# Six small matmuls of ones in each batch-layer's pause of TensorE, and three ScalarE operations in later slots

## The edit

PE gets six matmuls of the 128x128 tile of ones with itself behind slot 15 of every batch-layer but the last. They write the bank `R_STAGE`, whose content is then no longer needed, and wait for the copy of dt that reads it. On ScalarE the gate's first exponential goes from slot 11 to slot 14, the gate's logarithm from 13 to 15, the gate's last exponential from slot 15 to slot 1 of the next batch-layer (at the end of the sequence it stays), and the copy of dt from slot 12 to slot 13, ahead of the logarithm of the convolution's gate.

```diff
@@ scalar engine, loop over slots @@
                         rows_copy(T + 1)
+                    if s == 1 and T:
+                        gate_sigmoid(T - 1)
                     if s == 1 and tail and (T + 1) % BATCH == 0:
                         diagonal((T + 1) // BATCH)
...
                         conv_exp(T + 2, s // 11)
+                    if s == 13 and tail:
+                        dt_copy(T + 1)
                     if s in (9, 13) and head:
                         conv_log(T + 2, s // 13)
...
                         gate_relu(T)
-                    if s == 11:
+                    if s == 14:
                         gate_exp(T)
-                    if s == 12 and tail:
-                        dt_copy(T + 1)
-                    if s == 13:
+                    if s == 15:
                         gate_log(T)
-                    if s == 15:
+                    if s == 15 and not tail:
                         gate_sigmoid(T)
@@ tensor engine @@
-            def warm(count):
+            def warm(count, bank_=DA1_BANK):
                 for i in range(count):
-                    mm(psum[:, DA1_BANK, 0:128], ones[:, :], ones[:, :], start=True, stop=True)
+                    mm(psum[:, bank_, 0:128], ones[:, :], ones[:, :], start=True, stop=True)
...
                         sum_y(T, (5, 7, 8, 11, 12, 14).index(s))
+                    if s == 15 and tail:
+                        pe.wait_ge(S["dtc_ready"], T + 2)
+                        warm(6, R_STAGE)
                     if T == STEPS - 1:
                         last_step(s)
```

## The program it belongs to

```python
def mamba_block(x, ip_w, cw, cb, xp_w, dtp_w, dtp_b, A_log, Dp, op_w):
    xi, z = jnp.split(jnp.einsum("bsd,ed->bse", x, ip_w), 2, axis=-1)
    conv = jax.lax.conv_general_dilated(xi.transpose(0, 2, 1), cw[:, None, :], (1,),
                                        [(DC_ - 1, 0)], feature_group_count=DI_) + cb[:, None]
    xi = silu(conv.transpose(0, 2, 1))
    dt, Bm, Cm = jnp.split(jnp.einsum("bse,fe->bsf", xi, xp_w), [DR_, DR_ + DS_], axis=-1)
    dt = softplus(jnp.einsum("bsr,er->bse", dt, dtp_w) + dtp_b)
    dA = jnp.exp(dt[..., None] * -jnp.exp(A_log))
    dBu = dt[..., None] * Bm[:, :, None, :] * xi[..., None]
    # h = dA * h + dBu over the tokens;  y = sum over the 16 states of h * C
    y = (y + xi * Dp) * silu(z)
    return jnp.einsum("bse,de->bsd", y, op_w)
for l in range(4):
    h = h + mamba_block(rmsnorm(h, norm_w[l]), ...)
```

## Where the time went without the edit

| | before |
|---|---|
| median of three runs | 923.88 us |
| the profiled execution: its own time | 927.71 us |
| its span in the profile | 925.9 us |
| mean granted clock of TensorE | 0.927 |
| busy: PE, VectorE, ScalarE, GpSimd | 791.5, 754.2, 641.0, 584.3 us |
| 138 to 551 us (eleven batch-layers): PE, VectorE, ScalarE, GpSimd busy of 413 us | 347.5, 384.7, 329.0, 385.1 us |
| granted clock in 331 to 333 us, 333 to 335 us, 337 to 339 us, 339 to 341 us | 1.00, 0.81, 0.83, 1.00 |

### Its profile

The page is one execution under the profiler, slowest core; times in us unless marked ns, Lnnn a source line. Parts: engine busy times, 40 slices in busy tenths (PEclk is TensorE's granted clock), DMA queues, the critical chain, the costliest instruction groups (busy, mean ns, idle before and its releaser), DMA issues.

```text
span 925.9 us, 10960 instructions
## 1 busy us (share of the span) xinstructions
PE 791.5 (85%) x3184; PEld 520.2 (56%) x3184; DVE 754.2 (81%) x1111; ACT 641.0 (69%) x1408; POOL 584.3 (63%) x306
## 2 busy tenths in 40 slices
PE   8588888888888888978887877677999998979978
PEld 6255555555554555545555555455666665569843
DVE  1499998988999989999899999984887776757623
ACT  4697888777878778787887787663666675634423
POOL 2199999999999999999998888983000000014300
PEclk9589999998998999999989898789999999999979
DMA  3578274253452633435425335200000000000000
GB/s 113 229 273 285 72 251 140 90 172 129 163 173 95 228 115 120 172 102 187 150 80 202 121 141 180 95 0 1 1 1 1 0 1 1 1 0 1 0 1 23
DMA packets 16093, 95.11 MB, mean 103 GB/s; under 512 B 3204, under 2 KB 5608, under 8 KB 7848
## 3 DMA queue, kind: packets, MB, share of 16 engines
q1 hardware_dynamic: 16040, 94.49, 29.5%
HBM read 93.30 MB, written 1.18 MB: 102 GB/s over the span
## 4 chain that ended last, share of the span: by engine, by line
PE 44%; DVE 25%; issue 11%; ACT 5%; POOL 1%; DVEq 0%; POOLq 0%; ACTq 0%
PE psum L1524 10%; DVE hs L1234 8%; DVE psum L1252 5%; PE psum L1475 4%; DVE hs L1242 4%; PE psum L723 3%; PE psum L300 3%; PE psum L694 3%; PE psum L716 3%; PE psum L705 3%; PE psum L1490 2%; PE psum L1506 2%; PE psum L294 2%; PE psum L809 2%; PE psum L867 2%
## 5 line engine op out<-in xcount | busy, mean ns | idle before, releaser
L1419 POOL TENSOR_TENSOR hc<-hs,bc 128x1280 f32<-128x1280 f32 (+1 forms) x128 | 354.6, 2770 | 42.5 <-issue 23.0
L1524 PE MATMUL psum<-hc,ident 128*128 128x320 f32 (+1 forms) x1024 | 305.2, 451 | 12.7 <-POOL hc L1419 12.7
L1524 PEld LDWEIGHTS psum<-hc,ident 128*128 128x128 f32 x1024 | 206.9, 206 | 108.9 <-issue 28.6
L1242 DVE TENSOR_TENSOR_SCAN hs<-psum,drive 128x320 f32<-128x320 f32 x256 | 207.0, 809 | 13.7 <-ACT psum L965 11.1
L1407 POOL TENSOR_TENSOR drive<-uu,bc 128x640 f32<-128x640 f32 x128 | 198.4, 1550 | 17.9 <-DVE uu L1290 17.9
L1234 DVE TENSOR_TENSOR_SCAN hs<-drive,psum 128x640 f32<-128x640 f32 x128 | 188.1, 1470 | 0.1
L965 ACT ACTIVATE psum<-dt,nega 128x320 f32<-128x320 f32 x256 | 134.7, 526 | 74.2 <-DVE hs L1242 74.1
L1475 PE MATMUL psum<-hn,wtap 128*128 128x320 f32 x256 | 95.0, 526 | 38.9 <-DVE xi L1268 37.4
L975 ACT ACTIVATE drive<-dt,nega 128x319 f32<-128x319 f32 x256 | 127.7, 546 | 0.0
L408 POOL COPY dt<-hs 128x256 f32<-128x256 f32 (+1 forms) x8 | 3.1, 398 | 182.6 <-DVE hc L377 170.1
L1252 DVE TENSOR_TENSOR psum<-psum,bc 128x640 f32<-128x640 f32 x128 | 103.3, 807 | 0.1
(11 more groups left out here) (153 smaller groups left out, 1156.5 us busy)
## 6 DMA issues: line engine op xcount, KB each, us to landing
bc<-x_scratch SPq DMA_DIRECT2D x64, 1280.0 KB, 6.4
wtap<-w_taps SPq DMA_DIRECT2D x4, 512.0 KB, 6.8
win<-w_in SPq DMA_DIRECT2D x4, 256.0 KB, 5.9
wq<-w_q SPq DMA_DIRECT2D x2, 512.0 KB, 8.7
x_scratch<-xd SPq DMA_DIRECT2D x16, 40.0 KB, 1.5
wout<-w_out SPq DMA_DIRECT2D x4, 128.0 KB, 6.0
wk<-w_k SPq DMA_DIRECT2D x1, 512.0 KB, 8.2
wv<-w_v SPq DMA_DIRECT2D x1, 512.0 KB, 9.0
```

Source lines behind the costliest of these rows:

```text
L1242: V.tensor_tensor_scan(hs[:, 1, idx % OUTS, :], bank(DA1_BANK), dbu1[:, s % NBUF, :], 0.0, ALU.mult, ALU.add).then_inc(S["scan1_done"], 1)
L1419: pool.tensor_tensor(hc[:, :, slot_of(T, p), lo:], hs[:, :, slot_of(T, p), lo:], c_s, ALU.mult)\
L1524: i = mm(bank(Y_BANK + hf, lo), ident[:, :], hc[:, hf, slot_of(T, p).start + k, lo:], start=False, stop=p == SPAIRS - 1 and k == PAIR - 1)
```

## Forecast, written ahead of the run

VectorE's fixed chain of scans, stopping for PE's y sum and ScalarE's exponentials, was taken to set the pace. Stops of 25.2 + 11.1 = 36.3 us, less about 9, leave 27: 923.9 - 27 = 897 us, range 889 to 911.

## Timing with the edit

New time over old: 0.9753, so faster.

The changed kernel takes 901.53 us (900.6 to 902.14) beside 923.98 us (923.53 to 924.48) of the kernel before: the ratio is 0.9753, 95% interval 0.9741 to 0.9766, or 22.45 us less. The traces differ by more, 925.9 against 900.3 us of span, as the profiled execution of before lay above its median.

What follows compares the result with a forecast made beforehand.

Steps and rivals of the forecast that it cites:

- The stop at the gate product comes from the clock, and some 1.5 us of small matmuls keep it up at no cost on the path: PE before the x projection: twelve 128-column records, some 1.5 us, keep the clock up; its fall costs 1.65 us before the gate product.
- ScalarE's new slots remove two stops of 0.4 us a batch-layer; if only the clock stays as it was, the time is about 915 us: ScalarE: gate exponential (0.82 us) and dt copy (0.68 us), put behind awaited exponentials, give back about 0.8 us a batch-layer.
- 36.3 us of stops, less 9 us for the prologue and GpSimd: VectorE's stops, 25.2 us at the gate product plus 11.1 us for ScalarE, less about 9 us, leave 27 us of gain.
- GpSimd will hold up a faster VectorE now and then: GpSimd, busy 385.1 of 413 us, delays VectorE at times; covered, with stops in the prologue, by the deduction of about 9 us.

## Afterwards

### Why the prediction was right, and which terms were mis-sized

The main cause of the gain: in the kernel before, PE paused for 2.1 to 2.4 us ahead of the x projection in ten of the first twelve batch-layers, TensorE's granted clock then fell to its lower level (0.50, which is 1.2 GHz), eight matmul records on the way to VectorE's gate product took 3.4 to 4.1 instead of 2.42 us, and VectorE, the engine that sets the pace, stood still for 1.7 to 2.0 us. In the changed kernel no such fall comes behind that pause in any batch-layer that has the matmuls; VectorE's stops at the gate product fell from 25.2 to 4.6 us in the traces, which is most of the gain. The measured time fell from 923.98 to 901.53 us, against 897 us predicted with a range of 889 to 911.

Point by point:

- *The stop at the gate product comes from the clock, and some 1.5 us of small matmuls keep it up at no cost on the path.* Right in the changed kernel and, without the other part, in the first three layers. They took 1.50 us. Put in alone they brought 905.86 us (ratio 0.9804, 0.9734 to 0.9873), and three instead of six brought 908.17 us (0.9823, 0.9789 to 0.9858). With either of the two one fall of the clock was left, in the fourth layer, behind 2.19 and 2.86 us of remaining pause. The Trainium skill, "TensorE: Matmul & The Clock Gate", Part 1, says that the array's clock is passed at full or at half rate by how busy PE has been recently; the trace agrees, with a granted clock of 0.50 behind the pause of 2.36 us and 1.00 in the same place of the same batch-layer once the matmuls filled the pause.
- *ScalarE's new slots remove two stops of 0.4 us a batch-layer; if only the clock stays as it was, the time is about 915 us.* The mechanism was right (the stops for ScalarE fell from 11.1 to 4.2 us, the rest mostly in the prologue) but the step of pricing it apart from the clock failed. With ScalarE's order alone the kernel took 906.53 us (ratio 0.9797, 0.9738 to 0.9857), a gain of some 2% where the prediction had about 1%. The two stops stood between PE's last work and the xi that PE waits for, and PE's pause was 2.36 to 2.40 us. Without them it was 1.29 to 1.47 us wherever the convolution had been slow, no fall followed, and the gate stops went from 13 to 7. Each part alone gives some 2% and both together 2.5%: they are in the main two ways to shorten one pause, not two terms of a sum. The stops at the gate product fell by 18.3 us with the matmuls alone and by 11.9 us with ScalarE's order alone, but by 20.6 us with both.
- *36.3 us of stops, less 9 us for the prologue and GpSimd.* The term of 9 us was mis-sized. What the change cannot reach is already 8.8 us: 4.6 us at the gate of the last batch-layer, which has no extra matmuls, and 4.2 us for ScalarE, mostly in the prologue. On top of that VectorE's stops for GpSimd's driving term grew from 2.1 to 7.4 us, 5.3 us more. 36.3 - 8.8 - 5.3 = 22.2 us; the deduction should have been 14 us. The times measured fell by 22.45 us, but that the two numbers lie so close is partly luck, as the stops are those of two traces whose spans differ by 25.6 us. The other 3.4 us are in the traces as well: the first gate product came 1.4 us earlier, and from it to the last one VectorE was busy for 508.7 instead of 510.7 us.
- *GpSimd will hold up a faster VectorE now and then.* The reason was right, its weight was not seen. GpSimd's 385.1 busy of 413 us meant 35 us of work in a batch-layer of 37.6 us, so a batch-layer could gain 2.7 us at most, and the two with tap products only 0.8 us (38.1 to 37.3 us). With 1 us more GpSimd work in each batch-layer the changed kernel took 911.63 us and a batch-layer 35.83 instead of 34.93 us, while the kernel before took the same time with it (ratio 0.9992, 0.9957 to 1.0026): three of its batch-layers with two falls of the clock stayed at 37.6 to 37.7 us, and gains and losses in the others about cancelled. It isn't GpSimd alone, though: with 1.2 us of its work left out the ordinary batch-layers stayed at 34.9 us, since VectorE's own instructions fill 34.8 of them.

That the pause's length carries both effects rests on the pauses in these traces and on the run with three matmuls. No run lengthened the pause by itself, and the three moves of ScalarE's operations were not measured apart. Why a pause of 2.0 to 2.2 us is followed by half clock in some batch-layers and not in others was not settled.

### What to carry to other kernels

When PE pauses in every round of a loop, look at the granted clock behind the pause and at who waits for the matmuls there: a short pause can cost more behind it than in it. Before adding up two gains, ask whether both act through the same wait; in the first three layers here, behind a slow convolution and without the matmuls, the batch-layers in which VectorE had both stops (0.8 us together) also lost 1.9 us at the gate product, and the five without any such stop lost nothing there. And bound the gain of a round by the busy time of the busiest engines in it, round by round, with the rounds that carry extra work taken apart.

### What the runs showed of the hardware

- Across these traces, in the first three layers and behind the prologue, no pause ahead of the x projection of up to 1.88 us was followed by half clock in the work behind it. Of those of 2.04 to 2.19 us with ScalarE's order alone four of six were. In the kernel before all were, those of 2.14 to 2.27 us and those of 2.36 to 2.40 us, eight records behind them taking 3.4 to 4.1 us instead of 2.4. In the fourth layer one of 2.56 us was not, and one of 2.19 us behind six small matmuls was.
- A fall is not always costly: the changed kernel still has convolutions wholly or partly at half clock (3.5 to 4.1 instead of 2.4 us for eight records) behind pauses of 2.0 to 2.1 us in some batch-layers and not in others, and both kinds take 34.90 to 34.95 us.
- Time and work are not monotone where such falls are at play: with 1 us more GpSimd work in each, three neighbouring batch-layers of the kernel before took 35.8 us, less than the 36.6 to 37.7 us they had without it.
